# Attention in a fused block: the residual addition moved from VectorE to an identity product on TensorE and a copy on ScalarE

**Trace summary.** The page is one execution under the profiler, slowest core; times in us unless marked ns, Lnnn a source line. Parts: engine busy times, 40 slices in busy tenths (PEclk is TensorE's granted clock), DMA queues, the critical chain, the costliest instruction groups (busy, mean ns, idle before and its releaser), DMA issues. The chain is left out here.

```text
span 483.1 us, 6017 instructions
## 1 busy us (share of the span) xinstructions
PE 343.3 (71%) x1710; PEld 280.6 (58%) x1710; DVE 354.4 (73%) x1084; ACT 236.5 (49%) x431; POOL 269.4 (56%) x302
## 2 busy tenths in 40 slices
PE   6923589999999735877768895000989999999400
PEld 6902268888888524565657684000868888888200
DVE  6799289988888546899897957300179999999583
ACT  3688056677666323564555513200266666666200
POOL 8000677666661567675554666777206666667710
PEclk9999999999999956998977755555899999999855
DMA  8930314666664421121110111111502233211498
GB/s 242 354 125 1 104 45 153 210 217 223 219 217 153 145 77 54 44 55 39 44 47 31 56 48 51 58 58 55 172 0 83 92 88 92 89 45 44 154 343 263
DMA packets 45216, 55.48 MB, mean 115 GB/s; under 512 B 6694, under 2 KB 28736, under 8 KB 45184
## 3 DMA queue, kind: packets, MB, share of 16 engines
q1 hardware_dynamic: 32304, 35.40, 22.0%
q0 software_dynamic: 8512, 17.60, 12.7%
q10 hardware_dynamic: 4368, 2.10, 1.5%
HBM read 25.98 MB, written 29.10 MB: 114 GB/s over the span
## 5 line engine op out<-in xcount | busy, mean ns | idle before, releaser
L1109 ACT ACTIVATE hf<-psum,bcol 128x512 f32<-128x512 f32 x128 | 88.5, 692 | 64.6 <-PE psum L1046 61.5
L1015 POOL DMA_INDIRECT xg<-xn_dram,gidx x64 | 67.3, 1051 | 67.4 <-POOLq L1682 38.1
L1001 POOL DMA_INDIRECT yt_dram<-y_sb,target x64 | 67.9, 1061 | 52.7 <-DVE y_sb L1162 36.4
L1146 DVE TENSOR_TENSOR hl<-hf,hh 128x512 fp32r<-128x512 f32 x128 | 88.7, 703 | 4.8 <-ACT hh L1111 1.9
L1261 POOL DMA_INDIRECT yg<-y_dram,slot x64 | 60.9, 952 | 39.4 <-issue 17.6
L833 POOL DMA_INDIRECT xs_dram<-xns,place x64 | 62.2, 971 | 29.1 <-issue 17.7
L1135 DVE TENSOR_TENSOR xl<-psum,xh 128x512 fp32r<-128x512 f32 x32 | 21.9, 685 | 49.5 <-ACT xh L1094 49.5
L1042 PE MATMUL psum<-xh,wres 128*128 128x512 f32 x128 | 53.5, 418 | 4.1 <-ACT xh L1094 4.1
L1057 PE MATMUL psum<-hh,wres 128*128 128x512 f32 x128 | 52.5, 410 | 0.0
L1046 PE MATMUL psum<-xl,wres 128*128 128x512 f32 x128 | 50.9, 397 | 0.9 <-DVE xl L1135 0.9
L1043 PE MATMUL psum<-xh,wres 128*128 128x512 f32 x128 | 50.8, 397 | 0.0
(11 more groups left out here) (239 smaller groups left out, 737.0 us busy)
## 6 DMA issues: line engine op xcount, KB each, us to landing
yt_dram<-zeros SPq DMA_DIRECT2D x24, 256.0 KB, 3.5
ring<-yt_dram SPq DMA_DIRECT2D x24, 256.0 KB, 5.7
xs_dram<-zeros SPq DMA_DIRECT2D x16, 288.0 KB, 2.7
xg<-xs_dram SPq DMA_DIRECT2D x16, 288.0 KB, 2.8
wexp_raw<-in_L_ffn_w SPq DMA_DIRECT2D x16, 256.0 KB, 6.4
y_dram<-y_rows_out SPq DMA_DIRECT2D x16, 256.0 KB, 2.4
x_sb<-in_L_attn_x SPq DMA_DIRECT2D x8, 256.0 KB, 4.1
xn_dram<-xns SPq DMA_DIRECT2D x8, 256.0 KB, 6.3
```

Source lines behind the costliest of these rows:

```text
L1001: gp.indirect_dma_start(out=yt_dram, out_offset=bass.IndirectOffsetOnAxis(ap=target[:, j:j + 1], axis=0), in_=self.y_sb[:, s % YG, t], in_ ...
L1015: gp.indirect_dma_start(out=self.xg[:, s % 4, t], out_offset=None, in_=xn_dram, in_offset=bass.IndirectOffsetOnAxis(ap=gidx[:, j:j + 1], a ...
L1109: one = nc.scalar.activation(self.hf[:, c], bank[1 + c][:], ACT.Relu, bias=bcol[:, at:at + 1])
L1146: dve.tensor_tensor(self.hl[:, s % 2, c], self.hf[:, c], self.hh[:, s % 2, c].bitcast(F32), ALU.subtract).then_inc(hl_ready[c], 1)
```

**Starting point.**

- time, median of 3 runs (lowest to highest): 483.22 us (482.79 to 483.62)
- time of the profiled execution: 484.83 us
- its span: 483.1 us
- mean granted TensorE clock: 0.861
- PE busy: 343.3 us (71%)
- DVE busy: 354.4 us (73%)
- ACT busy: 236.5 us (49%)
- POOL busy: 269.4 us (56%)

**Task.**

```python
x = x + 0.5 * _L0_ffn_ref(_layernorm(x), wg, w1, b1, w2, b2)
x = x + _L0_attn_ref(_layernorm(x), Wq, bq, Wk, bk, Wv, bv, Wo, bo)
x = x + 0.5 * _L0_ffn_ref(_layernorm(x), wg, w1, b1, w2, b2)

def _L0_attn_ref(x, Wq, bq, Wk, bk, Wv, bv, Wo, bo):     # 16 heads of 8 channels
    q, k = elu(x @ Wq.T + bq) + 1, elu(x @ Wk.T + bk) + 1
    v = x @ Wv.T + bv
    kv = einsum('bthd,bthe->bhde', k, v)
    denom = einsum('bthd,bhd->bth', q, k.sum(axis=1))
    out = einsum('bthd,bhde->bthe', q, kv) / clip(denom, 1e-6)[..., None]
    return out @ Wo.T + bo

def _L0_ffn_ref(x, wg, w1, b1, w2, b2):                  # 8 experts, the best 2 for each token
    scores = softmax(x @ wg)
    ...
    # each expert takes at most 1024 tokens; relu(x @ w1 + b1) @ w2 + b2, weighted by the gates
```

**Modification.** For each group the projection in bank 7 gets one more product: the identity with the group's x (128x512, float32), which waits until x_sb of that group holds the first expert layer's sum. ScalarE copies the bank to x_sb (`x_out`) and raises `x_summed`, from step 2 on behind `anT_out`, and for the last two groups around the last `attT_out`. VectorE's `residual` is gone; its statistics stay, and those of group 6 stand earlier, where `residual(NG - 2)` stood.

```diff
--- before.py
+++ after.py
@@ -1358,6 +1358,8 @@
                     if n >= 2:
                         pe.wait_ge(raw_ready, min(n - 1, NG - 3))
                     nc.tensor.matmul(bank[7].rearrange("p (t c) -> p t c", c=C), ones2[:], bpair[:].unsqueeze(1).to_broadcast([2, GT, C]), start=True, stop=False)
+                    pe.wait_ge(yg_used[1], n + 1)
+                    nc.tensor.matmul(bank[7][:], ident[:], x_sb[:, GT * n:GT * n + GT].rearrange("p t c -> p (t c)"), start=False, stop=False)
                     pe.wait_ge(attT_ready, n + 1)
                     for t in range(GT):
                         at = slice(t * P, (t + 1) * P)
@@ -1447,6 +1449,10 @@
                         act.wait_ge(o_ready, n - 1)
                     nc.scalar.copy(self.attT[:, n % 2], bank[6][:]).then_inc(attT_ready, 1)
 
+                def x_out(n):
+                    act.wait_ge(o_ready, n + 1)
+                    nc.scalar.copy(x_sb[:, GT * n:GT * n + GT].rearrange("p t c -> p (t c)"), bank[7][:]).then_inc(x_summed, 1)
+
                 for s in range(NG + 1):
                     if 1 <= s < NG:
                         q_act(s - 1)
@@ -1464,6 +1470,8 @@
                         self.route.turned_out(act, s - 3)
                     if s < NG:
                         anT_out(s)
+                        if s >= 2:
+                            x_out(s - 2)
 
                     if s in (5, 7):
                         self.route.scalar_norm(act, s - 5)
@@ -1471,7 +1479,9 @@
                         self.route.scalar_gate(act, (s - 5) // 2)
 
                 self.route.raw_out(act, NG - 3)
+                x_out(NG - 2)
                 attT_out(NG - 1)
+                x_out(NG - 1)
                 self.route.scalar_norm(act, 4)
                 self.route.scalar_gate(act, 2)
                 self.route.scalar_norm(act, 5)
@@ -1565,11 +1575,6 @@
                         dve.wait_ge(att_turned, n - 1)
                     dve.tensor_tensor(self.att[:, u].rearrange("p t (h d) -> p t h d", d=HD), answers[:, :, 0:C].rearrange("p t (h d) -> p t h d", d=HD),
                                       self.den[:, u].unsqueeze(3).to_broadcast([P, GT, HEADS, HD]), ALU.mult).then_inc(att_ready, 1)
-
-                def residual(n):
-                    dve.wait_ge(o_ready, n + 1)
-                    xb = x_sb[:, GT * n:GT * n + GT]
-                    dve.tensor_tensor(xb, bank[7].rearrange("p (t c) -> p t c", c=C), xb, ALU.add).then_inc(x_summed, 1)
 
                 def statistics(n):
 
@@ -1609,7 +1614,6 @@
                     if s + 1 < NG:
                         add_rows(dve, s + 1, 0)
                     if s >= 2:
-                        residual(s - 2)
                         statistics(s - 2)
                     if s in (5, 7):
                         finish(route.place_steps(dve, ch, (s - 5) // 2))
@@ -1629,7 +1633,7 @@
                 divide(NG - 1)
                 ranks = route.top2_steps(dve, ch, 2)
                 advance(ranks, 3)
-                residual(NG - 2)
+                statistics(NG - 2)
                 for _ in ranks:
                     advance(scalars, 1)
                 finish(scalars)
@@ -1640,8 +1644,6 @@
                 for _ in route.mark_steps(dve, ch, 2):
                     advance(placing, 1)
                 finish(placing)
-                residual(NG - 1)
-                statistics(NG - 2)
                 statistics(NG - 1)
                 scalars = row_scalar_steps(ch, dve, 3 * PT, NT)
                 ranks = route.top2_steps(dve, ch, 3)
```

**Effect.** Change in run time: +2.0%.

The changed kernel takes 493.0 us, the median of 8 runs (490.58 to 493.83), against 483.15 us for the kernel before (8 runs). The ratio is 1.0201, 95% interval 1.0181 to 1.0222: slower by 9.7 us. The prediction was 486.3 us, range 483.9 to 489.5, so the direction was right and the size was not.

What follows compares the result with a forecast made beforehand. TensorE's group 6 query product was taken to bound the kernel through GpSimd's third send. From 483.15 us, +1.8 in step 6 and +0.8 one step earlier (+2.6), plus 0.5 for slack, gave 486.3 us, range 483.9 to 489.5.

Steps and rivals of the forecast that it cites:

- What sets the end: End of second expert layer's routing: GpSimd's third row send, at 258.35 us, waited 5.60 us for TensorE's group 6 query product.
- The product in step 6: TensorE, step 6: the added product at the lower clock, ahead of the group 6 query product, about +1.8 us.
- The steps before: VectorE, group 3, one step earlier: +0.8 us for copy and wait less the addition; steps before that absorb theirs.
- The saved additions buy nothing: VectorE: each removed addition, 0.69 us per group, is replaced by a longer wait, so nothing is gained.
- The slack behind the third send: Last placements, 5.3 us slack: placements 6 to 7 us later, sends 2.6; slack nearly used up, further 0.5 us likely.
- The way named for a faster outcome: VectorE paces steps 4 to 6: query product 2.1 us earlier, 481.1 us; chance of over 0.2% faster 0.08.

**Why the prediction was wrong in size.**

**The main cause of the slowdown** is where the new copy stands. ScalarE copies the projected sum only after its copy of a later group's transposes, VectorE's list has the statistics next and nothing passes them, and so VectorE stood still for 22.8 us in all (7 waits, up to 5.0 us), once in each step from step 2 to 7 and once behind them (in step s the projection of group s-2 is made; the step opens with VectorE's second addition of gathered rows). With that one copy moved ahead of the other, product and everything else kept, the kernel took 484.6 us in place of 493.0: 8.3 of the 9.7 us by the ratios (6.2 with the changed kernel's second batch, ratio 1.0158). With the statistics taken one step later instead, it took 484.9 us. The loss has two parts that come together: the longer way of the copy (0.9 us in a step at the same clock), and TensorE's clock, which in this order fell to its lower level earlier. The Trainium skill says in "PSUM — Partial Sum Buffer", section "Engine vs sequencer instructions", that the queues of ScalarE, VectorE and GpSimd are strict FIFO; the trace agrees, as the additions of gathered rows behind the statistics started without any idle time of their own once these were done (at 219.31 us, behind a wait of 4.97).

**What sets the end: right.** It was said that the time is set by GpSimd's third send of rows, which waits for TensorE's query product of group 6, as the sends behind it run on almost without a stop. That send moved from 258.35 to 267.82 us, and the span grew by 9.7.

**The product in step 6: right in place and size.** It was put at 1.8 us ahead of that query product. From the start of the projection's bias product to that of the next transposes it took 4.29 us there for 2.59 before, 1.7 us more. From the opening of step 6 (8.06 us late) to the send (9.47 us late) the delay grew by 1.4.

**The steps before: the step that failed.** For VectorE's wait on the late copy the prediction allowed +0.8 us from one step, step 5, and said that before it waits on gathers or on ScalarE would absorb the delay. At the opening of step 6 it was 8.06 us, of which 7.6 arose in steps 2 to 5. Three things were wrong in it. First, the delay of the copy was charged once, though it is in a loop: VectorE's last work on the keys releases TensorE's projection, that precedes the transposes, ScalarE copies these and then the sum, and VectorE opens the next step only after. A later sum in one step makes the next projection later too. Second, there was almost nothing to absorb it with in steps 3 and 4. The stage table of the kernel before shows it in its DVE column (18.38 of 20 us busy):

```profile
205.00:225.00 20.00, 14.22 (x90) 11.44 (x89) 18.38 (x92) 11.62 (x24) 13.24 (x15) 1.00 0.19 50
```

VectorE's waits there were 0.20 us on TensorE and 0.52 us on a gather in step 3 and none in step 4, so these two steps lost 3.66 and 2.66 us. Only in step 5 was it as foretold: waits of 1.27 and 0.47 us on ScalarE took up nearly all, and that step, for which the 0.8 us stood, added 0.2. Third, the sum has no term for a change of TensorE's clock, which before was at its higher level up to step 5. In the changed kernel it was already low in step 3, in both executions traced:

```profile
212.00:226.00 14.00, 12.48 (x56) 9.93 (x56) 8.65 (x42) 6.65 (x14) 8.02 (x9) 0.74 0.17 44
```

The columns are stretch, us, then busy us of PE, PEld, DVE, ACT and POOL, the granted clock (0.74), DMA share and GB/s; with the copy moved ahead the clock in the same stretch was 1.00. In step 3, of 3.5 us more from VectorE's last work on the keys to the statistics than with the copy ahead, about 2.5 are the clock and 0.9 the order of the copies.

**"The saved additions buy nothing": right, and far too mild.** VectorE's busy time fell by 5.8 us, and its wait for the summed x grew from 2.3 to 22.8 us.

**The slack behind the third send: right that it is nearly used up; the small cost was luck.** The last placements had been ready 5.26 us ahead of their send and were 1.16 us ahead (319.68 us for a send at 320.84). The cost was put at 0.5 us, and the stretch from the third send to the last grew by 0.2. But new waits cost 2.0 us there, and a wait for earlier sends to land, 3.28 us only in the trace before and 1.58 in this one, hid them.

**The way named for a faster outcome** was that VectorE paces the steps, so that three saved additions pull the query product forward by 2.1 us. VectorE did pace steps 3 and 4 in the kernel before. For that very reason a wait put into its list cost its full length there, less the addition saved (3.37 less 0.69 us in step 4, for 2.66 measured). Even with the copy moved ahead nothing was gained: ratio 1.0029 (1.0007 to 1.0051).

**The product itself** was the largest term of the sum, 1.8 of 3.1 us. Kept in full, with VectorE copying the bank at the place of its old addition, the kernel took 485.1 us, ratio 1.0008 (0.9975 to 1.0041). Without the product but with the late copy it took 487.9 us. So the product adds to the late copy's loss, 5.5 us by these runs (3.4 with that second batch), and little where the copy is early: 1.8 us, not clear of zero.

**Open:** why TensorE's clock falls earlier. The projection's bias product tells the level: 0.49 to 0.50 us at the higher, 0.79 at the lower. Ahead of the fall in step 3 of the changed kernel TensorE stood idle for 1.85 us before the transposes of the attention output, against 0.90 us with the copy ahead; yet with the late copy and no product it was 1.85 us too, the bias product of that step still took 0.49 us, and the level fell in step 4 (0.79). With the product kept and VectorE copying the bank, the idle time was 1.03 us, and the level was low in step 3 (0.79 us) and high again in steps 4 and 5 (0.50 and 0.49). The Trainium skill, "TensorE: Matmul & The Clock Gate", section "HAM oscillation — how this bites in real kernels", has waits for DMA between stretches of TensorE work put the clock down again. Here the waits are on VectorE. The longer ones of the changed kernel fit that, the fall behind 1.03 us does not plainly, and these runs don't part the idle time from the product as the trigger. How much of the 5.5 us is the clock and how much the product's own length was not measured by itself either. Open too is the part behind the last send: it lasted 142.3 to 142.7 us in the traces of the kernel before, of the changed one (both) and with VectorE copying, but 143.6 to 144.8 with ScalarE's copy moved ahead, without the product and with the later statistics. So differences of one or two microseconds between these kernels are not all made by the loop.

**What to carry to other kernels.**

When an operation moves to another engine, what counts is its place in that engine's list, and what stands next to it in the list of the engine that waits for it. Draw the loop from one step to the next before summing durations: a wait on it is paid in every turn that has no older wait to take it up, and VectorE's 18.38 busy us of 20 told that such waits were few here. In this kernel the copy of a finished accumulation belonged ahead of a copy that depends on later TensorE work; that an order like it is the better one elsewhere was not measured.

**What the runs showed of the hardware.**

TensorE's granted clock was at one of its two levels by stretches of a few microseconds, and the same bias product tells which: 0.49 to 0.50 us at the higher, 0.79 at the lower. The float32 identity product of 128x512 took 1.13 us at the higher and 2.08 at the lower. The unexpected part is that the order of two copies on ScalarE went with another clock on TensorE, with not one of TensorE's instructions changed. From 200 to 212 us TensorE was busy for 9.04 us in the changed kernel and for 10.00 with the copy moved ahead; from 212 to 226 us the granted clock was 0.74 and 1.00. Over the whole execution the mean granted clock was 0.854 to 0.867 in all runs of the changed kernel and 0.872 to 0.882 in the ten with the copy moved ahead. In step 3 the lower level made about 2.5 us of the 3.5 us between the two.

The level differs behind the sends as well. From 12 to 16 us behind the last send the granted clock was 1.00 in the kernel before, in the changed one and with VectorE copying, and 0.64 to 0.67 in the other four kernels, whose stretch from the last send to the end is 0.9 to 2.1 us longer than before.
